# One wait of GpSimd, for the copied values, ahead of the gathers of group 3 instead of two waits ahead of groups 3 and 6

**Trace summary.** The page is one execution under the profiler, slowest core; times in us unless marked ns, Lnnn a source line. Parts: engine busy times, 40 slices in busy tenths (PEclk is TensorE's granted clock), DMA queues, the critical chain, the costliest instruction groups (busy, mean ns, idle before and its releaser), DMA issues. The chain is left out here.

```text
span 1057.0 us, 18797 instructions
## 1 busy us (share of the span) xinstructions
PE 943.2 (89%) x5226; PEld 817.4 (77%) x5227; DVE 497.0 (47%) x1357; ACT 400.3 (38%) x1107; POOL 559.8 (53%) x574
## 2 busy tenths in 40 slices
PE   6999899899999878878887567999999999999994
PEld 5897667677777767666676457999999999999994
DVE  5788766766576666666666491111111111111111
ACT  3665433344253344343342243333333333333330
POOL 2077777777777777777776032333333333333331
PEclk8998976877689876778677678999999999999998
DMA  7355544554455455455454195656566565656651
GB/s 208 102 151 146 148 127 126 145 166 128 123 158 155 140 147 147 135 140 162 124 147 122 49 348 196 184 164 187 162 196 173 174 185 166 194 162 186 187 166 15
DMA packets 73069, 164.84 MB, mean 156 GB/s; under 512 B 11152, under 2 KB 40485, under 8 KB 72883
## 3 DMA queue, kind: packets, MB, share of 16 engines
q0 software_dynamic: 30336, 69.57, 27.0%
q1 hardware_dynamic: 42115, 94.07, 25.9%
q10 hardware_dynamic: 560, 0.52, 0.2%
HBM read 147.00 MB, written 17.12 MB: 155 GB/s over the span
## 5 line engine op out<-in xcount | busy, mean ns | idle before, releaser
L565 POOL DMA_INDIRECT gathered<-h_table,src_row x416 | 400.8, 964 | 128.8 <-issue 127.3
L885 PE MATMUL bank<-gathered,one_hot 128*128 128x260 f32 x832 | 278.1, 493 | 4.9 <-DVE gathered L1171 4.9
L885 PEld LDWEIGHTS bank<-gathered,one_hot 128*128 128x128 f32 x832 | 195.0, 246 | 52.4 <-issue 15.2
L1651 POOL DMA_INDIRECT out<-y,add_index x54 | 86.0, 1593 | 250.9 <-DVE y L1763 124.0
L1673 ACT ACTIVATE hiddenT<-bank,b_slot 128x128 f32<-128x128 f32 x432 | 123.4, 369 | 250.8 <-PE bank L1708 250.8
L1708 PEld LDWEIGHTS bank<-xgT,acc 128*128 128x128 f32 x1728 | 203.5, 194 | 2.7
L1708 PE MATMUL bank<-xgT,acc 128*128 128x128 f32 x1728 | 203.7, 277 | 0.0
L828 PEld LDWEIGHTS bank<-adc,w_sb 128*128 128x128 f32 x832 | 130.3, 231 | 87.9 <-issue 81.0
L1726 PE MATMUL bank<-w_sb,hiddenT 128*128 x864 | 196.5, 381 | 0.0
L828 PE MATMUL bank<-adc,w_sb 128*128 x832 | 126.0, 279 | 58.7 <-ACT w_sb L662 56.9
L1726 PEld LDWEIGHTS bank<-w_sb,hiddenT 128*128 128x128 f32 x864 | 160.0, 190 | 21.4 <-issue 1.2
(11 more groups left out here) (238 smaller groups left out, 700.6 us busy)
## 6 DMA issues: line engine op xcount, KB each, us to landing
acc<-in_L_ffn_W SPq DMA_DIRECT2D x54, 1024.0 KB, 6.0
w_sb<-key_table SPq DMA_DIRECT2D x26, 512.0 KB, 4.2
w_sb<-in_L_ffn_W SPq DMA_DIRECT2D x8, 1024.0 KB, 11.9
gathered<-h_table,src_row POOLq DMA_INDIRECT x416, 2.8
h_table<-acc SPq DMA_DIRECT2D x25, 130.0 KB, 1.9
out<-w_sb SPq DMA_DIRECT2D x5, 512.0 KB
xn_table<-w_sb SPq DMA_DIRECT2D x5, 512.0 KB, 4.0
xs<-in_x SPq DMA_DIRECT2D x3, 640.0 KB, 10.5
```

Source lines behind the costliest of these rows:

```text
L565: pool.indirect_dma_start(gathered[:, r, j, :], None, h_table, bass.IndirectOffsetOnAxis(ap=src_row[:, t:t + 1], axis=0)).then_inc(gather_ ...
L885: mm = pe.matmul(sum_bank[r % SUMS][:, 0:ROW], one_hot[:, r, j, :], gathered[:, r, j, :], start=(j == 0), stop=(j == G - 1))
L1651: pool.indirect_dma_start(out, bass.IndirectOffsetOnAxis(ap=add_index[:, k:k + 1], axis=0), y[:, k, :], None, compute_op=ALU.add).then_inc ...
```

**Starting point.**

| what | value |
| --- | --- |
| median of 3 runs | 1058.36 us (1053.84 to 1059.36) |
| the profiled execution | 1058.83 us, its span 1057.0 us |
| PE busy | 943.2 us, 89% of the span |
| VectorE busy | 497.0 us, 47% |
| ScalarE busy | 400.3 us, 38% |
| GpSimd busy | 559.8 us, 53% |
| gathers (L565) | 416, 400.8 us busy, 964 ns each |

**Reference program.**

```python
xn = _layernorm(x, axis=-1)
x = x + gnn(xn, edge_index, ...) + mix(xn[None], ...)[0]
x = x + ffn(_layernorm(x, axis=-1)[None], ...)[0]
...
# gnn: graph attention, 4 heads of 64
h = (x @ W).reshape(n, HEADS, C)
logits = a_src[src] + a_dst[dst]          # leaky relu, exp, divided by the sum over dst
out = jax.ops.segment_sum(alpha[:, :, None] * h[src], dst, num_segments=n)
...
# mix: linear attention, 4 heads of 32
k = jax.nn.softmax(keys, axis=2)          # over all nodes
context = jnp.einsum('bhld,bhle->bhde', k, v)
out = jnp.einsum('bhde,bhld->bhle', context, q)
...
# ffn: top 2 of 8 experts, 256 -> 1024 -> 256 with gelu
```

**Modification.** GpSimd no longer waits for the copied keys ahead of the gathers of group 3, nor for the copied values ahead of those of group 6. It waits for the copied values ahead of those of group 3.

```diff
@@ -557,8 +557,6 @@
                             pool.wait_ge(summed, c * NGRP + s + 1)
                             pool.sem_inc(waited, 1)
                             if s == 3:
-                                pool.wait_ge(k_copied, KGRP)
-                            if s == 6:
                                 pool.wait_ge(v_copied, KGRP)
                             for j in range(G):
                                 t = s * G + j
```

**Predicted.** The prediction took GpSimd's chain of 416 gathers to bound the edge stage. Adding a 6.4 us hold ahead of group 3 to 1058.4 us gave 1064.8 us, range 1060.5 to 1068.5.

**Effect.** The kernel now needs 0.72% more time.

The changed kernel takes 1064.23 us (median of 10 runs, 1061.84 to 1065.23), the kernel before 1056.15 us (10 runs, 1053.07 to 1059.36). The ratio is 1.0072, with a 95% interval of 1.0054 to 1.009: 7.6 us slower (0.0072 x 1056.15), between 5.7 and 9.5.

What follows compares the result with a forecast made beforehand.

Steps and rivals of the forecast that it cites:

- The main cause: Start of the edge stage: the wait for the values, moved ahead of group 3, holds GpSimd's stage-bounding gather chain, costing 6.4 us.
- That the two waits taken out were free: Ahead of groups 3 and 6: keys copied before 60.76, group 3 reached at 66.98; values at 73.27, group 6 at 82.02.
- The size of the hold: Ahead of group 3: GpSimd arrives at about 66.98, is let go at about 73.3 to 73.5, costing 6.4 us.
- That nothing makes it good later: Rest of the edge stage and after: early gather delay is not made up; routing and expert stages are shifted whole.
- The forecast's strongest way to the other side: Later gathers lose less in the few long ones, some 6.6 us in all, winning the delay back: 1057 us.
- Where the lead runs out: VectorE's use of gathered groups: groups 3 to 7 still land before use; from group 8 the delay shows in full.
- The last gather's place: End of the gather chain: the last gather moves from 577.88 to about 584.3 us.
- The total: Whole kernel: 1058.4 + 6.4 = 1064.8 us, range 1060.5 to 1068.5; chance of slower by over 0.5% 0.68.

**Why the prediction was right, point by point.**

**The main cause.** The change makes the kernel 7.6 us slower because GpSimd now stands still for 6.5 us ahead of the gathers of group 3, until ScalarE has copied the last values, and the chain of GpSimd's 416 gathers sets the pace of the edge stage: VectorE first waits for a gather at 101.04 and goes on doing so, 83 times and 128.4 us in all. The trace shows the hold: 6.84 us of idle time ended by ScalarE's last copy, where 0.30 is normal. That a hold costs its own length is shown by moving the same wait, with the one for the keys taken out in every case. Holds are from one trace each, losses from the measured ratios. The kernel before had a median of 1056.15 us beside the changed kernel and of 1055.23 us beside the other three:

| wait for the values ahead of group | hold of GpSimd, us | time over the kernel before, us (95%) | difference of the medians, us |
| --- | --- | --- | --- |
| 6 | 0 | 0.2 (-1.7 to 2.2) | 0.0 |
| 3 (the change) | 6.5 | 7.6 (5.7 to 9.5) | 8.1 |
| 2 | 11.35 | 12.2 (9.6 to 15.0) | 11.2 |
| 0 | 21.8 | 22.7 (19.0 to 26.3) | 23.0 |

**That the two waits taken out were free** was right: with the wait for the keys removed and the one for the values left ahead of group 6 the ratio is 1.0002, and no gather there waits beyond the normal 0.30 us. For the wait for the values ahead of group 6 only the trace says so. A wait whose condition is met before the engine arrives costs nothing that these runs can measure.

**The size of the hold**, forecast at 6.4 us from two rows of before (group 3 reached at 66.98, the last copy ended at 73.27, GpSimd let go at about 73.4), was 6.54 us in the trace.

**That nothing makes it good later** was right. The gathers' chain, from the first gather's start to the last one's and without the hold, is 526.4 us long in the trace of before (577.88 - 51.48), 523.5 with the wait at group 6 (575.56 - 52.03), 524.5 in the changed kernel (581.55 - 50.53 - 6.54), 524.0 with the wait at group 2 (586.48 - 51.13 - 11.35) and 524.7 with it at group 0 (598.04 - 73.30). It varies by 2.9 us between executions and not with the hold. The forecast's strongest way to the other side, that the long gathers would win the delay back, did not come: with the largest hold the chain is no shorter than with none. What follows the last gather's start takes 476.5 us in the changed kernel (1058.0 - 581.55), 477.1 with the wait at group 6 (1052.7 - 575.56), 476.9 with it at group 2 (1063.4 - 586.48) and 477.3 with it at group 0 (1075.3 - 598.04). The four differ by 0.8 us while the hold goes from 0 to 21.8 us, so the routing and the experts are only shifted. The trace of before stands apart with 479.1 us (1057.0 - 577.88). That is not the waits' doing, as the kernel with the wait at group 6, which has no hold either, took 477.1.

**Where the lead runs out** was a step placed wrongly, without effect on the sum. The forecast had groups 3 to 7 land in time and the delay in full from group 8. In the changed kernel VectorE first waited at group 7 (101.04), and in the kernel before it had not waited until group 11 (115.22), so the pace of the gathers takes over later in the kernel before than the forecast said and earlier in the changed one. The delay was not there at group 8, which VectorE took up at 104.41 against 104.63; it was nearly whole only at group 12 (6.2 us, counted from the first gather), once both kernels had used up their lead.

**The last gather's place**, forecast to move from 577.88 to about 584.3, is 581.55 in the profiled execution. Its first gather starts 0.95 us earlier (50.53 against 51.48), and its chain without the hold is 1.9 us shorter than that of before, which is the spread seen above and not the change; the kernel with the wait at group 6, which has no hold, has a chain 2.9 us shorter than before's. With the 2.7 us by which what follows is shorter, that accounts for the small difference of the profiled spans: 6.54 - 0.95 - 1.92 - 2.67 = 1.0 us. One pair of traces would have given 1.0 us for this change; only the repeated times give its price.

**The total**, forecast at 1064.8 us from 1058.4 + 6.4, was measured as 1064.23. The agreement is partly luck: the median of before settled at 1056.15 us with more runs, and the difference is 7.6 us and not 6.4. By the ratios all three kernels with a hold lost 0.9 to 1.1 us more than it (7.6 against 6.5, 12.2 against 11.35, 22.7 against 21.8), each within its interval; by the medians the excess is 1.5, -0.1 and 1.2 us. So a small cost beside the hold is neither shown nor excluded.

**What paces the gathers.** A gather's row lasts 0.95 us, the next starts 1.25 us after that row's start, and its data land 2.8 us after issue by the median, so the chain is one of issuing and not of moving data. The Trainium skill, "Perfetto Trace Analysis", section "DMA Instruction — SWDGE (GPSIMD)", says that the end of such a row is the moment when the last descriptor has been generated and not when the data have moved. The traces agree that the data land later, with 0.95 against 2.8 us. The Trainium skill, "DMA: Bandwidth & Descriptors", section "SWDGE vs HWDGE vs iDMA", says that GpSimd's cores compute these descriptors in software. No run here shows where they are computed. What the traces show is that the pace of 1.25 us is the same while the gathers are ahead by several groups and while VectorE waits for them.

**What to carry to other kernels.**

An engine that issues without a hole, while the engines behind it wait for what it issues, is the bound of its stage, even where its busy share is 53% and TensorE's is 89%. Here 0.30 us of issue stood between any two of 416 gathers, VectorE still waited for them at the last groups, and holds of 6.5, 11.35 and 21.8 us cost 7.6, 12.2 and 22.7 us. A lead that such an engine builds up before the others begin is no slack if they use it up before the stage ends: VectorE did so at 3.2 us a group against 5 us a group of gathers, and what was lost of the lead was lost in full. To price a wait, compare when the engine arrives with when the condition is met: three groups later the same wait cost nothing.

**What the runs showed that was not expected.**

GpSimd's own pace is not quite the same in each execution. The median gather took 949 ns in the trace of before and in that with the wait at group 0, and 946 ns in the other three; the long ones (up to 1.98 us) add to it, and the hold-free chain came to between 523.5 and 526.4 us. That is a spread of 2.9 us, beside a range of 6.3 us in the times of before (1053.07 to 1059.36). From the last gather's start to GpSimd's next instruction, while the last groups are summed, the five traces took 23.9 us (wait at group 6), 24.6 (group 2), 25.35 (group 0), 25.6 (the change) and 28.1 (before), in no order of the hold. No cause was found for either spread. Effects of a few microseconds are therefore read from repeated times, and a single pair of traces serves only for where they arise.
